# Attention in a graph and transformer layer: four score banks in a ring that the transposed output rows share, and scores four units ahead

## What was changed

The score ring gets bank 6 as a fourth bank, and the transposed output rows go through the same ring: all uses of the ring, units and row chunks, are listed in the order in which TensorE issues them, use k takes bank k mod 4, and waits until use k-4 has been read. Scores are issued four units ahead instead of three. The float32 exponentials of odd units move from the attention's page to the scratch that the projections use, four slots instead of three, and the float16 ones have seven slots instead of five.

```diff
@@ -59,8 +59,8 @@
 QK_SCALE = HD ** -0.5
 MASKED = -60000.0
 MASK_GAIN = 2048.0
-R32, R16 = 3, 5
-AHEAD = 3
+R32, R16 = 4, 7
+AHEAD = 4
 PAGE = 5160
 EXPERTS = 4
 VH = 2 * (HD + 1)
@@ -155,10 +155,10 @@
 
         def exps32(x, v, w):
             at = v // 2 % R32 * 500
-            return page[x["p"]][0:P, at:at + w]
+            return scratch[0:P, at:at + w]
 
         def exps16(x, v, w, part):
-            at = R32 * 500 + (2 * (v % R16) + part) * (PROB // 2)
+            at = (2 * (v % R16) + part) * (PROB // 2)
             return page[x["p"]][0:P, at:at + PROB // 2].bitcast(F16)[:, 0:w]
 
         def values(x):
@@ -407,7 +407,8 @@
                    for x in ATT]
         E_TWINS = (twin[0], twin[3])
         BASE = 16
-        S_BANKS, M_BANKS, O_BANKS = (0, 1, 7), (2, 5), (3, 4)
+        S_BANKS, M_BANKS, O_BANKS = (0, 1, 6, 7), (2, 5), (3, 4)
+        NS = len(S_BANKS)
 
 
 
@@ -423,6 +424,23 @@
                 elif e + after - nu == u and before:
                     yield before, c
 
+        def score_uses(x):
+
+
+            nu = len(x["units"])
+            order = [(h, h // 2, h % 2) for h in range(H)]
+            uses = [("unit", x["u0"] + u) for u in range(AHEAD)]
+            for h in range(H):
+                for u in range(nu):
+                    if u + AHEAD < nu or h + 1 < H:
+                        uses.append(("unit", x["u0"] + h * nu + u + AHEAD))
+                    for hd, c in pairs_due(x, u, 4, order[h], order[h - 1] if h else None):
+                        uses.append(("rows", x["p0"] + NC * hd[1] + c))
+            for u in range(nu, nu + 6):
+                for hd, c in due(x, u, 4, order[H - 1], None):
+                    uses.append(("rows", x["p0"] + NC * hd[1] + c))
+            return uses
+
         def head_loop(body):
 
             order = [(h, h // 2, h % 2) for h in range(H)]
@@ -445,6 +463,18 @@
 
             return [page[x["ring"]][:, 0:KD * N].bitcast(F16)[:, (4 * par + j) * N:(4 * par + j + 1) * N]
                     for j in range(4)]
+
+        USES = [use for x in ATT for use in score_uses(x)]
+        USE = {use: k for k, use in enumerate(USES)}
+
+        def score_bank(kind, n):
+
+            return bank[S_BANKS[USE[kind, n] % NS]]
+
+        def held(kind, n):
+
+            k = USE[kind, n]
+            return USES[k - NS] if k >= NS else None
 
         block = ctx.enter_context(nc.Block())
 
@@ -899,17 +929,24 @@
                         mm = pe.matmul(o, l, r, start=(m == 0), stop=(m == len(todo) - 1), skip_group_check=True)
                     mm.then_inc(a_mm, 1)
 
+                def bank_free(kind, n):
+
+                    was = held(kind, n)
+                    if was and was[0] == "rows":
+                        pe.wait_ge(o_ev, was[1] + 1 + 1)
+                    elif was and was[1] % 2:
+                        pe.wait_ge(s_exp, was[1] + 1 + 3)
+                    elif was:
+                        pe.wait_ge(d_low, was[1] // 2 + 1 + 2)
+
                 def scores(hd, u):
 
                     h, i, par = hd
                     k_both, k_high, q_high, q_low = operands(x, par)
                     c, pieces = units[u]
                     n = x["u0"] + h * nu + u
-                    b = bank[S_BANKS[n % 3]]
-                    if (n - 3) % 2:
-                        pe.wait_ge(s_exp, n - 3 + 1 + 3)
-                    else:
-                        pe.wait_ge(d_low, (n - 3) // 2 + 1 + 2)
+                    b = score_bank("unit", n)
+                    bank_free("unit", n)
                     todo = []
                     for s, n0, w, at, diagonal in pieces:
                         t0 = CH[c][0] + n0
@@ -969,9 +1006,9 @@
 
                     n = x["p0"] + NC * hd[1] + c
                     pe.wait_ge(o_norm, x["b0"] + NC * hd[0] + c + 1 + 2)
-                    pe.wait_ge(o_ev, n + 1)
+                    bank_free("rows", n)
                     for j in range(CH[c][1] // P):
-                        mm = pe.transpose(bank[6][:, j * P:(j + 1) * P], out_rows(x, c)[:, j * 128:(j + 1) * 128],
+                        mm = pe.transpose(score_bank("rows", n)[:, j * P:(j + 1) * P], out_rows(x, c)[:, j * 128:(j + 1) * 128],
                                           ident[0:P, 0:P])
                     mm.then_inc(o_tr, 1)
 
@@ -1203,7 +1240,7 @@
                     n, (n0, w) = x["p0"] + NC * hd[1] + c, CH[c]
                     act.wait_ge(o_tr, n + 1 + NC)
                     act.activation(page[x["o"]][:, 0:KD * N].bitcast(F16)[:, bass.ds(hd[1] * N + n0, w)],
-                                   bank[6][:, 0:w], ACT.Copy).then_inc(o_hi, 1)
+                                   score_bank("rows", n)[:, 0:w], ACT.Copy).then_inc(o_hi, 1)
 
                 def head(hd, before, after):
 
@@ -1563,7 +1600,7 @@
                 dve.wait_ge(row_ld, 16 * (a + 2))
                 dve.memset(values(x).rearrange("p h s c -> p (h s) c")[:, :, HD:HD + 1], 1.0)
                 dve.memset(values(x).rearrange("p h s c -> p (h s) c")[:, :, VH - 1:VH], 0.0)
-                dve.memset(page[x["p"]][0:P, R32 * 500:R32 * 500 + R16 * PROB].bitcast(F16).rearrange(
+                dve.memset(page[x["p"]][0:P, 0:R16 * PROB].bitcast(F16).rearrange(
                     "p (s n) -> p s n", n=PROB)[:, :, 500:PROB], 0.0)
                 for par in range(2):
                     last = dve.memset(operands(x, par)[1][HD:HD + NT, :], 1.0 / QK_SCALE)
@@ -1589,7 +1626,7 @@
                     if n % 2 == 0:
                         w = sum(piece[2] for piece in units[u][1])
                         dve.wait_ge(s_exp, n + 1 + 3)
-                        dve.tensor_tensor(exps16(x, n, w, 1), bank[S_BANKS[n % 3]][0:P, 0:w], exps16(x, n, w, 0),
+                        dve.tensor_tensor(exps16(x, n, w, 1), score_bank("unit", n)[0:P, 0:w], exps16(x, n, w, 0),
                                           ALU.subtract).then_inc(d_low, 1)
 
                 def maxima(h, par, e):
@@ -1635,7 +1672,7 @@
                     hi, lo = (page[x["o"]][:, 0:KD * N].bitcast(F16)[:, bass.ds(hd[1] * N + (p * KD * N + n0), w)]
                               for p in range(2))
                     dve.wait_ge(o_hi, n + 1)
-                    dve.tensor_tensor(lo, bank[6][:, 0:w], hi, ALU.subtract).then_inc(o_ev, 1)
+                    dve.tensor_tensor(lo, score_bank("rows", n)[:, 0:w], hi, ALU.subtract).then_inc(o_ev, 1)
 
                 def head(hd, before, after):
 
```

## What the kernel has to compute

```python
q = (q_in @ Wq.T + bq).reshape(B, T, H, HD) * HD ** (-0.5)
k = (kv_in @ Wk.T + bk).reshape(B, S, H, HD)
v = (kv_in @ Wv.T + bv).reshape(B, S, H, HD)
att = jax.nn.softmax(jnp.einsum('bthd,bshd->bhts', q, k), axis=-1)
o = jnp.einsum('bhts,bshd->bthd', att, v).reshape(B, T, D)
return o @ out_w.T + out_b
```

## Where the time went without the edit

| what | value |
|---|---|
| time, median of 3 runs | 2046.87 us (2046.13 to 2048.93) |
| the profiled execution | 2044.92 us, span 2042.6 us |
| TensorE busy | 1738.6 us, 85% |
| VectorE busy | 1148.1 us, 56% |
| ScalarE busy | 939.5 us, 46% |
| GpSimd busy | 799.1 us, 39% |
| chain that ended last | TensorE 57%, VectorE 24%, ScalarE 4% |
| of it, VectorE's maximum reductions (L1600) | 10% |
| of it, VectorE's subtractions for even units (L1592) | 4% |

### Profiler output for the unedited kernel

The page is one execution under the profiler, slowest core; times in us unless marked ns, Lnnn a source line. Parts: engine busy times, 40 slices in busy tenths (PEclk is TensorE's granted clock), DMA queues, the critical chain, the costliest instruction groups (busy, mean ns, idle before and its releaser), DMA issues.

```text
span 2042.6 us, 41718 instructions
## 1 busy us (share of the span) xinstructions
PE 1738.6 (85%) x13975; PEld 1122.3 (55%) x13975; DVE 1148.1 (56%) x1874; ACT 939.5 (46%) x1714; POOL 799.1 (39%) x775
## 2 busy tenths in 40 slices
PE   3699999779995797988898977788888888849998
PEld 2366565435555454666654556664556666525565
DVE  6566565630058446888833366773578887583200
ACT  2233333322110644888764436672268888235400
POOL 5576666431300501544473014334035444594000
PEclk9899999989995698999999989998999999859999
DMA  4576676410001411212111012223111212221000
GB/s 111 153 189 168 159 180 164 98 40 16 21 0 66 162 30 32 51 28 52 48 45 44 19 35 60 64 56 118 43 42 43 50 29 53 91 77 32 0 25 25
DMA packets 79614, 139.02 MB, mean 68 GB/s; under 512 B 31200, under 2 KB 37122, under 8 KB 78712
## 3 DMA queue, kind: packets, MB, share of 16 engines
q1 hardware_dynamic: 40828, 76.68, 15.0%
q0 software_dynamic: 35840, 41.15, 7.8%
q10 hardware_dynamic: 2800, 19.20, 2.5%
HBM read 93.18 MB, written 12.80 MB: 52 GB/s over the span
## 4 chain that ended last, share of the span: by engine, by line
PE 57%; DVE 24%; DMA 5%; issue 5%; ACT 4%; SPq 2%; POOL 1%; DVEq 1%; ACTq 0%; POOLq 0%
PE twin L694 19%; DVE mxs L1600 10%; PE twin L722 6%; PE twin L772 5%; PE twin L922 5%; DVE pages L1592 4%; PE twin L795 4%; PE twin L778 3%; PE twin L899 3%; DMA pages<-pages 3%; PE twin L1008 3%; PE twin L844 2%; PE twin L950 2%; SPq L496 1%; PE twin L828 1%
## 5 line engine op out<-in xcount | busy, mean ns | idle before, releaser
L663 POOL TENSOR_TENSOR pages<-pages 125x500 f16<-125x500 f32 x260 | 290.0, 1115 | 642.6 <-ACT pages L1196 642.2
L694 PE MATMUL twin<-pages,slots 128*128 128x500 f16 (+1 forms) x2304 | 421.9, 346 | 32.3 <-DVE pages L1309 7.5
L922 PE MATMUL twin<-pages 128*125 128x500 f16 (+7 forms) x1312 | 330.0, 350 | 56.8 <-DVE pages L1592 51.0
L1600 DVE TENSOR_REDUCE mxs<-twin 125x1 f32<-125x500 f32 (+2 forms) x544 | 328.1, 640 | 73.6 <-PE twin L899 73.2
L694 PEld LDWEIGHTS twin<-pages,slots 128*128 x2304 | 227.4, 99 | 226.9 <-issue 53.1
L1309 DVE TENSOR_TENSOR pages<-scratch,pages 128x500 f32 (+1 forms) x180 | 131.6, 743 | 251.0 <-ACT pages L1060 244.7
L639 POOL DMA_INDIRECT pages<-proj_d,turns x160 | 198.8, 1243 | 109.6 <-PE twin L778 56.0
L899 PE MATMUL twin<-pages 128*125 128x500 f16 (+3 forms) x624 | 179.9, 351 | 50.6 <-DVE mxs L1600 30.1
L1592 DVE TENSOR_TENSOR pages<-twin,pages 125x500 f16<-125x500 f32 x260 | 171.7, 662 | 77.1 <-ACT twin L1200 76.8
L619 POOL TENSOR_SCALAR stage<-stage 128x512 f32<-128x512 f32 x113 | 85.5, 756 | 303.4 <-DMA stage<-in_spinT 154.1
L1194 ACT ACTIVATE pages<-twin 125x500 f32<-125x500 f32 x260 | 156.3, 601 | 97.0 <-PE twin L922 94.7
(11 more groups left out here) (193 smaller groups left out, 2354.7 us busy)
## 6 DMA issues: line engine op xcount, KB each, us to landing
pages<-pages SPq DMA_DIRECT2D x144, 156.2 KB, 3.0
pages<-in_eaT SPq DMA_DIRECT2D x40, 250.0 KB, 5.3
stage<-in_m1T SPq DMA_DIRECT2D x16, 256.0 KB, 6.0
stage<-in_m2T SPq DMA_DIRECT2D x16, 256.0 KB, 2.7
pages<-pages SPq DMA_DIRECT2D x12, 317.4 KB
turns<-pages SPq DMA_DIRECT2D x12, 317.4 KB
stage<-in_wihT SPq DMA_DIRECT2D x12, 256.0 KB, 3.2
stage<-in_whhT SPq DMA_DIRECT2D x12, 256.0 KB, 2.7
```

What stands on the lines that cost most here:

```text
L663: pool.tensor_tensor(exps16(x, n, w, 1), exps32(x, n, w), exps16(x, n, w, 0), ALU.subtract).then_inc(p_low, 1)
L694: mm = pe.matmul(bank[c][:, 0:w], slot(u)[:, s, k, bass.ds(i * 128, 128)], split(xp)[:, r, k, n0:n0 + w], start=(m == 0), stop=(m == len(t ...
L922: mm = pe.matmul(o, l, r, start=(m == 0), stop=(m == len(todo) - 1), skip_group_check=True)
L1600: dve.tensor_reduce(mxs[:, par, t:t + len(pieces), k0 // 500], b[0:P, 0:len(pieces) * w].rearrange("p (a n) -> p a n", a=len(pieces)), AX. ...
```

## Expected

The prediction took TensorE's waits for VectorE's even-unit subtraction in the three attentions (109 waits, 51.0 us) as all the change can take back. It summed 2047 - 25 + 17 = 2039 us, range 2014 to 2066 us.

## On the chip

The edit cost 0.85% of the run time.

The changed kernel takes 2065.03 us (median of 5 runs, 2059.64 to 2068.61), the kernel before 2046.87 us (2040.28 to 2053.15): a ratio of 1.0085, 95% interval 1.0065 to 1.0105, so it is slower by 0.65 to 1.05%, some 17 us. The profiled executions show spans of 2062.8 and 2042.6 us at nearly the same mean granted TensorE clock (0.939 and 0.941) and nearly the same busy times (TensorE 1744.3 and 1738.6 us, VectorE 1149.1 and 1148.1 us). What changed is mostly waiting: TensorE's idle time, the span less its busy time, went from 304.0 to 318.5 us.

What follows compares the result with a forecast made beforehand.

Steps and rivals of the forecast that it cites:

- the price of the turns: In the attentions, output rows taking ring banks delay scores behind them: 24 turns inside the maxima's steps at 0.7 us, 17 us lost.
- The strongest way to slower: The turns use up the lead: nearly all 36 cost two tight steps of 0.7 us, 50 us against 25 gained, 2072 us.
- the gain of 25 us: In the three attentions, ScalarE's longer lead recovers 14/29 of TensorE's 51.0 us wait for VectorE's even-unit subtraction, some 25 us.
- the wait keeps its place: TensorE's wait before scoring: step u still needs unit u's bank free, now to score u+4 instead of u+3.
- needs no further bank: The TensorE-VectorE loop of subtraction, scores, maxima matmul and two maximum reductions needs no further bank and stays, 2.7 us for two units.
- the longer rings of exponentials remove no wait: The deeper rings of exponentials were seen to remove no wait; no time was counted for them.

## Review

### Why the prediction was wrong

The main cause of the measured loss is that the transposed output rows sit in the score ring while scores are issued four ahead. For three steps behind a turn of such rows a score then waits for a unit one younger than otherwise, and where that is an even unit, its subtraction stands on VectorE behind maximum reductions. With the lead cut to three in those steps alone, everything else as changed, the kernel took 2033.39 us instead of 2065.03 us (ratios to the kernel before 0.9939 and 1.0085, some 30 us), and TensorE's wait for the subtraction went from 60.4 to 30.6 us.

The forecast was 2039 us: 25 us gained, because ScalarE gets a longer lead, less 17 us lost at the turns. The run with the turns' steps put back to a lead of three measures both terms. All of the change but its turns took 2033.39 us, some 12 us less than before (0.9939), and the turns cost some 30 us: -12 + 30 is about the +17 measured. Both steps of the sum failed, each by 13 us.

- The first step that failed is the price of the turns, put at 24 turns of 0.7 us, 17 us. It measured some 30 us, about 1 us for each of the 30 turns that scores follow (the other 6 come after the last scores of an attention). The prediction counted one late subtraction a turn, behind two reductions of 1.26 us. Where a turn falls on an even unit (counted over all heads), which 17 of the 30 do, two scores behind it wait for an even unit. In the timeline of one turn three reductions stood before each of the two subtractions (1.86 and 1.92 us), before the second also VectorE's share of the turned rows (0.58 us); TensorE waited 0.52 and 1.57 us. The strongest way to slower that the prediction named, the lead used up by the turns, is what happened, at 2065 instead of 2072 us; its two terms, 50 and 25 us, were both too large.
- The other is the gain of 25 us. It rested on the 14 times that VectorE waited for ScalarE's exponentials in the cross attention standing for 14 of the 29 waits of TensorE there. The trace of the kernel before doesn't bear that out: VectorE had stood idle before none of the 29 subtractions that ended these waits, and over the whole span before 5 of 109, with 1.5 us of TensorE's waits. The waits that did fall, by 19.5 us near a head's end, came back as waits of the next head's first score, which four ahead brings forward to that place: for the shifts, which VectorE makes from that head's maxima and which that score needs, 5.4 to 19.5 us, and 6.8 us with no cause in the profile. Issuing that score a step later took 14 us of these waits away, and other waits took their place (2060.8 us, TensorE idle 318.1 instead of 318.5 us). That some 12 us were gained all the same is luck for the prediction: in the traces TensorE's wait for the loads of the next head's operands is 7.6 us shorter (19.6 to 12.0 us) and its busy time 5.5 us; what of the change does that stays open.
- That the wait keeps its place with four ahead was right: step u scores unit u+4 into unit u's bank, as before step u scored u+3 into unit u's, and the waits for units 10 to 20 of the even heads were 19.6 us before and after. That the loop of TensorE and VectorE "needs no further bank" was not: the same four banks with scores three ahead leave one bank between, and took 2019.94 us with 1.9 us of that wait left, against 51.0 us. The fourth bank was worth 26 us as slack; the change spent it on the lead.
- That ScalarE comes too early to the emptying of the rows (41.2 us of idle time before it, against 11.5 us before the change) looked like a cause in the trace and is not the main one: with three ahead behind the turns 34.0 us of that idle time were left and the kernel took 2033.39 us; with the emptying a unit later 9.9 us were left and it took 2069.2 us, though there the rows also held their bank longer (20.5 us of new waits).
- That the longer rings of exponentials remove no wait was right: alone in the kernel before they took 2046.24 us, 1.0007 of it (0.999 to 1.0023).

### What to carry to other kernels

A further buffer in a ring can be spent on issuing earlier or on waiting later, and not on both: if the distance grows with the ring, each reuse waits for the same step as before. Count, for each use, which step's result its buffer waits for, and do it anew where a second kind of tile joins the ring, since each such tile takes one place from the next uses; then look what stands ahead of the releasing instruction in its engine's order, and whether that engine had been idle before it: only then can an earlier input help. The page "Perfetto Trace Analysis" of the Trainium skill, section Optimization Strategy, says that the same gap repeating on the engine that should be busy can mean that there are too few buffers; the wait of 51.0 us in 109 pieces bears that out, as four banks with scores three ahead left 1.9 us of it, but four banks with scores four ahead made it 60.4 us, so the number of buffers alone doesn't decide it.

### What the runs showed that was not expected

Of the chip itself nothing. Of the program: a wait for a load moved with the rest. TensorE's wait of the maxima's matmuls for the next head's operands was 19.6 us in the kernel before and 22.5 us in the kernel with four banks and scores three ahead, but 6.3 us in the changed kernel and 12.0 us with the lead cut to three behind the turns alone. In the program these loads are issued once a head's first score is done, and four ahead brings that score forward by a step. So a part may be the earlier load, and a part that the stalls at the turns hide the load; that was read from the traces and not tried by itself.
